# Three chained blocks on eight cores: one gated product moved ahead on VectorE, two more filler matmuls between score pairs

## The chip, the cores and the metric

The kernel runs on the 8 NeuronCores of one Trainium2 chip. The cores share nothing: each takes 2 of the 16 sequences. The metric is the device time of the slowest core in microseconds. Times are given as the median of several runs; a run's profile adds, for each core, the span from its first to its last instruction and TensorE's mean granted clock (1.00 is 2.4 GHz, 0.50 is 1.2 GHz).

## The reference, cut to what matters

The input x (16 sequences of 128 rows by 128 features) goes through four conditioned parts: a 16-head attention block with layer norm, a graph attention block, a third block with rotary attention beside a gated MLP, and a conditioned RMS norm. The change lies in the third block, whose reference is

```python
q, k, v, ff, ff_gate = split(units @ proj_in_w)        # 16 heads of 64; FF = 512
q, k = rotated(q), rotated(k)
score = einsum('bhsd,bhSd->bhsS', q * SCALE, k * SCALE) + attention_mask
attn = einsum('bhsS,bhSd->bhsd', softmax(score), v)
attn_out = concat(attn) @ attn_proj_w + attn_proj_b
ff_out = (ff * fused_gelu(ff_gate)) @ ff_proj_w + ff_proj_b
return hidden_states + attn_out + ff_out
```

The product `ff * fused_gelu(ff_gate)` is what is called the gated product below. It does not depend on the scores.

## The kernel before, in words

The program is written by hand: each engine has its own list of operations in a fixed order, and semaphores tie the lists together. All data stay on the core; SyncE issues the loads at the start and two stores at the end. `b` is the sequence (0 or 1), `r` a group of four of the 16 heads (0 to 3), so that one group fills one 128 by 512 PSUM bank.

In the third block TensorE first makes the projections: `project(b, j)` (L598), where j = 0 to 3 are queries and keys, 4 and 5 the values, 6 the gate (`ff_gate`) and 7 the other factor (`ff`). These results rotate through banks 1, 2 and 7. `rough(b, r)` (L645) makes approximate bf16 scores; VectorE's `maxima2(b, r)` (L1177, its work on L1186 and L1188) takes the row maxima of each of the group's four heads from them, and when four groups of a sequence are done, `shifts2(b)` (L1192 to L1207, five small dependent instructions) splits the negated maxima into three bf16 parts. TensorE's `shift_t(b)` (L659) turns them, ScalarE copies them (L1555).

`scores2_pair(b, p)` (L666, its matmuls on L681 and L684) then makes the exact transposed scores of groups 2p and 2p+1, shift included, into banks 2, 7, 1, 2, 7, 1, ... in this order. The first pair needs banks 2 and 7. Bank 2 was last used by `project(1, 6)`, which ScalarE's `gates(1)` (L1550) empties; bank 7 by `project(0, 7)`, which VectorE's `gated(0)` (L1209, its work on L1212) empties. The second pair needs bank 1, last used by `project(1, 7)` and emptied by `gated(1)`, and bank 2 again, emptied by `masked(0, 0)` (L1215, L1217), which adds the mask to the first group's scores. ScalarE takes the exponentials (L1560), `values2` (L689, L701) multiplies them with the values, VectorE divides by the sums (L1224, L1230), TensorE turns the results (L711) and applies the output weights (L725); `joined_mlp` (L715, L719) applies the MLP's output weights to the gated products of both sequences. A short chain of VectorE, GpSimd and DMA ends the program.

TensorE's list around the change (L834 to L846) is: `shift_t(0)`, `rough(1, 2)`, `rough(1, 3)`, `project(0, 7)`, `project(1, 7)`, `scores2_pair(0, 0)`, `busy(FILL["shift"], 3)`, `scores2_pair(0, 1)`, `shift_t(1)`, `values2(0, 0)`, `values2(0, 1)`, `scores2_pair(1, 0)`. `busy(n, into)` (L349 to L352) issues n filler ("junk") matmuls of 128 by 128 by 512 in bf16 on constant data into a bank that is not read; here it is bank 3, last read by `maxima2(0, 3)`, and it carries no wait. `FILL` (L50) holds n for each place.

VectorE's list (L1355 to L1366) is `maxima2(1, 0)` to `maxima2(1, 3)`, `shifts2(1)`, `gated(0)`, `gated(1)`, `masked(0, 0)` to `masked(0, 3)`. The waits that matter stand in these lines:

```python
def gated(b):
    dve.wait_ge(c_gel, b + 1)
    dve.wait_ge(c_pj[b], 8)          # project(b, 7) done
...
for m in (n, n + 1):                 # in scores2_pair
    if m < len(ST_BANK):
...
        pe.wait_ge(c_ff if j0 == 7 else c_gel, b0 + 1)
    else:
        pe.wait_ge(c_SM, m - len(ST_BANK) + 1)
```

Of the kernel before, what the change touches and what calls it, by code (L numbers as in the profile page):

```python
# [47 lines left out]
START = 6  # L48

FILL = {"units": 1, "rows": 3, "copies": 2, "graph": 2, "graph_exps": 8, "rotated_last": 3, "rotated": 4, "second_units": 2,  # L50
        "rough": 4, "shift": 1}


def columns(*pieces):
# [20 lines left out]
def build(nc, x, early, cond_r, w0, w1, wc, bc, cst_d, adj, w2, w_rest, masks, out):  # L75
    ctx = ExitStack()
    with ctx:
# [232 lines left out]
        def pj_bank(b, j):  # L310
            return bank[PJ_BANK[PJ_PLACE[b, j] % len(PJ_BANK)]]
# [554 lines left out]
        def _(dve):  # L866
# [310 lines left out]
            def maxima2(b, r):  # L1177
                half, c0 = r % 2, 4 * (r // 2)
                n = RG_ORDER.index((b, r))
                if n == 0:  # L1180
                    dve.wait_ge(d_mask, 16)
                if n >= 2:
                    b0, r0 = RG_ORDER[n - 2]
                    dve.wait_ge(c_jk[b0], 4 * r0 + 4)
                dve.wait_ge(c_G[b], r + 1)
                dve.memset(carrier[:, 2 * NB + 4 * b + r:2 * NB + 4 * b + r + 1], 0.0)  # L1186
                for c in range(4):
                    dve.tensor_tensor_reduce(junk[:, n % 2, c, :], bank[RG_BANK[b][r]][:, c * S:(c + 1) * S], mask_sb[:, 0, b, :],  # L1188
                                             1.0, -3e38, ALU.add, ALU.max, m2[:, b, half, c0 + c:c0 + c + 1])\
                        .then_inc(c_jk[b], 1)  # L1190

            def shifts2(b):  # L1192

                parts = nm2[:, b, :].rearrange("p (h n) -> p h n", h=2)
                dve.wait_ge(c_jk[b], 16)
                dve.wait_ge(s_const, 7)
                dve.tensor_scalar(parts[:, :, 0:8], m2[:, b, :, :], -1.0, None, ALU.mult).then_inc(c_nm, 1)
                dve.wait_ge(c_nm, 5 * b + 1)
                dve.scalar_tensor_tensor(out=mr2[:, b, 0, :, :], in0=m2[:, b, :, :], scalar=-1.0, in1=parts[:, :, 0:8],
                                         op0=ALU.mult, op1=ALU.subtract).then_inc(c_nm, 1)  # L1200
                dve.wait_ge(c_nm, 5 * b + 2)
                dve.tensor_copy(parts[:, :, 8:16], mr2[:, b, 0, :, :]).then_inc(c_nm, 1)
                dve.wait_ge(c_nm, 5 * b + 3)
                dve.tensor_tensor(mr2[:, b, 1, :, :], mr2[:, b, 0, :, :], parts[:, :, 8:16], ALU.subtract)\
                    .then_inc(c_nm, 1)
                dve.wait_ge(c_nm, 5 * b + 4)
                dve.tensor_copy(parts[:, :, 16:24], mr2[:, b, 1, :, :]).then_inc(c_nm, 1)  # L1207

            def gated(b):  # L1209
                dve.wait_ge(c_gel, b + 1)  # L1210
                dve.wait_ge(c_pj[b], 8)
                dve.scalar_tensor_tensor(out=ffT[:, b, :, :].rearrange("p c s -> p (c s)"), in0=pj_bank(b, 7)[:, :],  # L1212
                                         scalar=inv_s, in1=gel[:, b, :], op0=ALU.mult, op1=ALU.mult).then_inc(c_ff, 1)
# [141 lines left out]
            maxima2(1, 0)  # L1355
            maxima2(1, 1)
            maxima2(1, 2)
            maxima2(1, 3)
            shifts2(1)
            gated(0)  # L1360
            gated(1)

            masked(0, 0)
# [520 lines left out]
```

## Time and profile before

| what | us |
|---|---|
| median of 3 runs (lowest, highest) | 123.22 (122.74, 123.92) |
| the profiled execution | 123.02 |
| its span on the slowest cores (0 and 5) | 121.2 |
| its span on core 2 | 115.1 |
| its span on the other five cores | 119.6 to 121.1 |

All times inside the program are counted from the first instruction of the core named. The 1.8 us between the span of 121.2 us and the execution's 123.02 us lie before and after the instructions. The profile page divides the span into 40 slices, here of 3.03 us each.

### The profile page before, as it was taken

The numbers are of one execution on the slowest core, as the hardware profiler recorded it, in microseconds if no ns is written. First come the engines' busy times: TensorE is split into PE (matmuls) and PEld (weight loads), VectorE is DVE, ScalarE is ACT, GpSimd is POOL, SyncE is SP. The second block draws the span as 40 slices with busy tenths as digits, with TensorE's granted clock in tenths as the row PEclk, the third lists the DMA queues.
The fourth block names the chain that finished last, engine by engine and source line by source line (L and its number), as shares of the span: only waits on it lengthen the run. The fifth ranks groups of instructions, "written<-read, shape, count | busy, mean of one in ns | idle before, by whom it ended". The sixth has DMA issues, their size and how long they took to land.

```text
span 121.2 us, 2003 instructions; the slowest of 8 cores (115.1 to 121.2 us)
## 1 busy us (share of the span) xinstructions
PE 100.0 (82%) x717; PEld 75.7 (62%) x717; DVE 72.5 (60%) x262; ACT 52.8 (44%) x108; POOL 31.3 (26%) x57
## 2 busy tenths in 40 slices
PE   5549885779999884899979979999579999999930
PEld 2238554557447562598457447668458989999830
DVE  0424987931657999818709859968962423255432
ACT  4126685556233627130392575789513404132110
POOL 6302851721033254060602642550000000000110
PEclk9976999555569999555799999999985555999998
DMA  4799999810000000000000000000000000000001
GB/s 78 129 208 219 349 348 307 357 36 0 5 3 3 0 0 0 0 0 0 0 0 5 0 0 0 0 5 5 0 0 0 0 5 0 0 0 0 5 0 43
DMA packets 2030, 6.40 MB, mean 53 GB/s; under 512 B 226, under 2 KB 868, under 8 KB 1764
## 3 DMA queue, kind: packets, MB, share of 16 engines
q1 hardware_dynamic: 2020, 6.27, 18.2%
q8 instruction: 6, 0.10, 0.3%
q14 instruction: 4, 0.03, 0.1%
HBM read 6.14 MB, written 0.13 MB: 52 GB/s over the span
## 4 chain that ended last, share of the span: by engine, by line
PE 46%; DVE 20%; DMA 11%; issue 10%; SPq 4%; ACT 4%; POOL 2%; POOLq 1%; DVEq 0%
DMA w2raw<-in_w 11%; PE bank L681 6%; PE bank L701 6%; PE bank L465 3%; PE bank L719 3%; PE bank L638 3%; PE bank L567 2%; PE bank L625 2%; PE bank L621 2%; PE bank L547 2%; PE bank L725 2%; PE bank L629 2%; PE bank L453 2%; DVE xn L1140 2%; PE bank L622 2%
## 5 line engine op out<-in xcount | busy, mean ns | idle before, releaser
L352 PE MATMUL bank<-warm 128*128 128x512 bf16 x42 | 13.9, 447 | 1.3 <-POOL warm L1664 1.3
L1751 POOL TENSOR_TENSOR rs<-ms,neg_half 128x1 f32<-128x1 f32 x2 | 1.2, 582 | 36.9 <-DVE ms L1243 36.9
L1560 ACT ACTIVATE P<-P 128x512 f32<-128x512 f32 x8 | 4.9, 631 | 12.7 <-DVE P L1217 12.7
L681 PE MATMUL bank<-qkT 64*128 64x128 f32 x64 | 8.4, 390 | 2.1 <-DVE ffT L1212 1.8
L701 PE MATMUL bank<-V,P 128*128 128x65 f32 x64 | 9.3, 308 | 0.0
L701 PEld LDWEIGHTS bank<-V,P 128*128 128x128 f32 x64 | 9.1, 227 | 0.0
L1741 POOL TENSOR_TENSOR qkt<-rcos,rsin 128x256 f32<-128x256 f32 x8 | 6.2, 774 | 11.3 <-DVE rsin L1172 11.3
L1706 POOL TENSOR_TENSOR w2l<-w2raw,w2h 128x512 fp32r<-128x512 f32 x6 | 7.6, 1274 | 5.5 <-ACT w2h L1453 5.5
L1217 DVE TENSOR_TENSOR P<-bank,mask_sb 128x512 f32<-128x512 f32 x8 | 5.2, 686 | 6.4 <-PE bank L684 6.4
L681 PEld LDWEIGHTS bank<-qkT 64*128 64x128 f32 x64 | 7.0, 256 | 3.2 <-issue 2.7
L352 PEld LDWEIGHTS bank<-warm 128*128 128x128 bf16 x42 | 4.3, 109 | 5.5 <-issue 2.9
L1188 DVE CUSTOM_DVE_ANT_0 junk<-bank,mask_sb 128x128 f32<-128x128 f32 x32 | 7.2, 287 | 0.0
L383 PE MATMUL bank<-ut,w_sb 128*128 128x256 f32 x16 | 5.4, 498 | 1.6 <-DMA w_sb<-in_w 1.6
L1537 ACT ACTIVATE qkT<-bank 128x512 f32<-128x512 f32 x8 | 4.8, 597 | 3.7 <-PE bank L638 3.6
L1532 ACT ACTIVATE qkt<-bank 128x512 f32<-128x512 f32 x8 | 4.7, 598 | 3.4 <-PE bank L625 3.2
L899 DVE SCALAR_TENSOR_TENSOR pack<-bank,early_sb,rnd 128x256 fp32r<-128x256 f32 x8 | 3.8, 483 | 3.9 <-ACT rnd L1421 3.8
L621 PE MATMUL bank<-w2h,uTh 128*128 128x512 f32 x12 | 5.4, 452 | 0.8 <-ACT uTh L1526 0.8
L465 PE MATMUL bank<-P,V 128*32 128x128 f32 x64 | 4.8, 421 | 1.5 <-ACT P L1463 1.5
L1224 DVE RECIPROCAL rc<-bank 128x4 f32<-128x4 f32 x8 | 1.5, 182 | 7.7 <-PE bank L701 7.7
L961 DVE TENSOR_REDUCE m<-bank 128x4 f32<-128x512 f32 x8 | 5.0, 684 | 1.2 <-PE bank L393 1.2
L383 PEld LDWEIGHTS bank<-ut,w_sb 128*128 128x128 f32 x16 | 4.0, 260 | 2.7 <-DMA w_sb<-in_w 2.0
L1172 DVE TENSOR_TENSOR rsin<-qkt,cst_sb 128x128 f32<-128x128 f32 x16 | 5.5, 382 | 0.0
(225 smaller groups left out, 245.9 us busy)
## 6 DMA issues: line engine op xcount, KB each, us to landing
w2raw<-in_w SPq DMA_DIRECT2D x1, 1536.0 KB, 13.9
w_rest_sb<-in_w_rest SPq DMA_DIRECT2D x1, 1280.0 KB, 16.5
w_sb<-in_w SPq DMA_DIRECT2D x1, 576.0 KB, 5.6
w_sb<-in_w SPq DMA_DIRECT2D x1, 528.0 KB, 14.1
bc_sb<-in_bc SPq DMA_DIRECT2D x1, 454.0 KB, 8.4
adj_sb<-in_adj SPq DMA_DIRECT2D x1, 440.0 KB, 10.6
wc_sb<-in_wc SPq DMA_DIRECT2D x1, 320.0 KB, 9.6
cst_sb<-in_cst_d SPq DMA_DIRECT2D x1, 270.0 KB, 9.3
```

Of the source, the lines that this page charges most:

```text
L352: pe.matmul(bank[into][:, :], warm[:, 0:P], warm[:, :], start=True, stop=True)
L383: pe.matmul(qk_bank(n, c)[:, 0:NB * S], w0c("qk"[n])[:, c * P:(c + 1) * P], ut[:, :, :].rearrange("p b s -> p (b s)"), start=True, stop=Tr ...
L465: last = pe.matmul(bank[VT_BANK[b]][c * VW0:(c + 1) * VW0, r * S:(r + 1) * S], V0[:, b, G * r + c, :], P0[:, b, r, c * S:(c + 1) * S], sta ...
L621: pe.matmul(dst[:, :], uTh[:, b, :], w2h[:, cs], start=True, stop=False)
L681: pe.matmul(st_bank(b, 2 * p + h // 64)[:, c * S:(c + 1) * S], qkT[h:h + 64, b, 1, 4 * p + c, :], qkT[h:h + 64, b, 0, 4 * p + c, :], start ...
L701: last = pe.matmul(pv_bank(b, r)[:, c * (HD2 + 1):(c + 1) * (HD2 + 1)], P2[:, b, r, c * S:(c + 1) * S], V2[:, b, 2 * (c0 + c) + half, :], ...
L961: dve.tensor_reduce(m0[:, b, r, :], bank[S0_BANK[b][r]][:, :].rearrange("p (c k) -> p c k", c=NC0), AX, ALU.max).then_inc(a_max, 1)
L1172: last = dve.tensor_tensor(rsin[:, b, j % 2, :, x1:x1 + ROT // 2], src[:, :, x0:x0 + ROT // 2], cst("sin")[:, x1:x1 + ROT // 2].unsqueeze( ...
L1188: dve.tensor_tensor_reduce(junk[:, n % 2, c, :], bank[RG_BANK[b][r]][:, c * S:(c + 1) * S], mask_sb[:, 0, b, :], 1.0, -3e38, ALU.add, ALU. ...
L1217: dve.tensor_tensor(P2[:, b, r, :].rearrange("p (h q) -> p h q", h=G), st_bank(b, r)[:, :].rearrange("p (h q) -> p h q", h=G), mask_sb[:, ...
L1706: pool.tensor_tensor(w2l[:, cs], w2raw[:, cs], w2h[:, cs].bitcast(F32), ALU.subtract).then_inc(s_w2l, 1)
L1741: pool.tensor_tensor(qkt[:, b, j, :].rearrange("p (h d) -> p h d", d=HD2)[:, :, 0:ROT], rcos[:, b, j % 2, :, :], rsin[:, b, j % 2, :, :], ...
```

## The change

On VectorE `gated(0)` moves from behind `shifts2(1)` to ahead of `maxima2(1, 3)`. On TensorE three filler matmuls instead of one stand between the first and the second pair of scores. Nothing else differs.

```diff
-        "rough": 4, "shift": 1}
+        "rough": 4, "shift": 3}
...
             maxima2(1, 2)
+            gated(0)
             maxima2(1, 3)
             shifts2(1)
-            gated(0)
             gated(1)
```

## Rows read from the trace of the kernel before

**Rows 1.** The page: busy tenths of TensorE and granted clock, 40 slices, core 5.

```profile
PE   5549885779999884899979979999579999999930
PEclk9976999555569999555799999999985555999998
```

**Rows 2.** Spans and mean granted clock by core.

```profile
core 2: 115.1 us, clock 0.882
...
core 5: 121.2 us, clock 0.828
```

**Rows 3.** The page of core 2: granted clock in its 40 slices.

```profile
PEclk9999999955555999655599999999999999999995
```

**Rows 4.** Waits of TensorE on core 5, 84 to 100 us: total, times, longest.

```profile
PE bank L681 <- DVE ffT L1212: 1.8, 1, 1.8
```

**Rows 5.** Timeline of core 5's TensorE: start, duration, count [idle before <- releaser].

```profile
76.25 1.03 PE L352 MATMUL bank<-warm 128*128 128x512 bf16 x4
...
84.46 2.05 PE L629 MATMUL bank<-uT,w_rest_sb 128*128 128x128 f32 x16
88.27 0.49 PE L681 MATMUL bank<-qkT 64*128 64x128 f32 x4 [1.76 <-DVE ffT L1212]
...
89.56 0.25 PE L684 MATMUL bank<-mT,sel 64*128 64x128 bf16 x2
89.74 0.60 PE L352 MATMUL bank<-warm 128*128 128x512 bf16 x1
90.65 0.80 PE L681 MATMUL bank<-qkT 64*128 64x128 f32 x4 [0.30 <-DVE P L1217]
```

**Rows 6.** Timeline of core 5's VectorE, the same columns.

```profile
85.58 0.06 DVE L1186 MEMSET carrier<- 128x1 f32 x1
...
86.51 0.17 DVE L1197 TENSOR_SCALAR nm<-m 128x16 bf16<-128x16 f32 x1
...
87.43 1.28 DVE L1212 SCALAR_TENSOR_TENSOR ffT<-bank,gel 128x512 f32<-128x512 f32 x2
89.81 1.29 DVE L1217 TENSOR_TENSOR P<-bank,mask_sb 128x512 f32<-128x512 f32 x2 [1.10 <-PE bank L684]
```

**Rows 7.** Timeline of core 5's ScalarE.

```profile
83.76 1.09 ACT L1550 ACTIVATE gel<-bank 128x512 f32<-128x512 f32 x2
84.73 0.29 ACT L1555 ACTIVATE mT<-bank 128x128 bf16<-128x128 f32 x1
```

**Rows 8.** Timeline of core 2's TensorE.

```profile
88.11 0.49 PE L681 MATMUL bank<-qkT 64*128 64x128 f32 x4 [1.75 <-DVE ffT L1212]
...
90.50 0.49 PE L681 MATMUL bank<-qkT 64*128 64x128 f32 x4 [0.84 <-DVE P L1217]
...
109.56 1.16 PE L725 MATMUL bank<-w_rest_sb,OT 128*128 128x128 f32 x8 [0.69 <-ACT OT L1565]
```

**Rows 9.** Three stretches of core 5: busy time by engine, PEclk, DMA.

```profile
90.65:97.04 6.39, 6.39 (x41) 5.88 (x41) 2.35 (x5) 2.62 (x5) 0.00 (x0) 0.50 0.00 0
97.04:105.67 8.63, 8.63 (x61) 8.09 (x60) 2.50 (x6) 1.82 (x3) 0.00 (x0) 0.63 0.01 2
105.67:116.84 11.17, 10.48 (x101) 9.87 (x100) 5.06 (x17) 2.91 (x5) 0.55 (x1) 1.00 0.01 1
```

**Rows 10.** The same three stretches of the work on core 2.

```profile
90.50:93.92 3.42, 3.42 (x41) 3.20 (x41) 2.25 (x5) 2.54 (x5) 0.00 (x0) 1.00 0.00 0
93.92:99.55 5.63, 5.63 (x61) 5.38 (x61) 2.50 (x6) 1.91 (x4) 0.00 (x0) 1.00 0.01 3
99.55:110.72 11.17, 10.48 (x101) 9.87 (x100) 5.06 (x17) 2.90 (x5) 0.55 (x1) 1.00 0.01 1
```

**Rows 11.** Timeline of core 6's TensorE, the end of its first pair.

```profile
86.71 0.49 PE L681 MATMUL bank<-qkT 64*128 64x128 f32 x4 [1.75 <-DVE ffT L1212]
...
88.00 0.33 PE L684 MATMUL bank<-mT,sel 64*128 64x128 bf16 x2
```

**Rows 12.** A stretch of core 5 ahead of the change's place.

```profile
60.00:72.00 12.00, 10.14 (x55) 6.45 (x54) 7.37 (x24) 7.54 (x15) 3.97 (x6) 1.00 0.00 1
```

## The prediction

> **What bounds the kernel now.** I read the page's slices first. On core 5 TensorE is busy in nearly every slice of the last third, so the end of the program is TensorE's own work, and its granted clock stands at full speed from slice 21 on, except for four slices at 0.5 and one at 0.8, from about 90 to 103 us [rows 1]. Then the spans by core: core 2 does the same work in 115.1 us where core 5 needs 121.2 [rows 2]. The slices of core 2 show why: it has no low stretch in the last third [rows 3]. The chip has made the experiment for us, and core 2 is the control.
>
> The waits and the timeline of TensorE say what comes ahead of the fall. Two projections end at 84.46 + 2.05 = 86.51 us; then TensorE stands idle for 1.76 us until the first pair of scores at 88.27, and the engine it waits for is VectorE with the first gated product [rows 4, 5]. The pair takes until 89.81. One filler matmul follows, there is a last wait of 0.30 us for VectorE's mask, and the second pair starts at 90.65; filler and pair already run at the low clock (0.60 us for the filler, 0.80 instead of 0.49 us for the first four score matmuls) [rows 5]. From there to TensorE's last matmul core 5 takes 6.39 + 8.63 + 11.17 = 26.19 us [rows 9] and core 2 3.42 + 5.63 + 11.17 = 20.22 us [rows 10]. The difference, 5.97 us, is the price of the low clock; the third stretch, at full clock on both, is equal to the hundredth.
>
> **The move of the gated product.** Nothing is added or removed on VectorE; one instruction changes place. VectorE starts `maxima2(1, 3)` at 85.58, the shifts at 86.51, and the two gated products at 87.43, which end at 88.71 [rows 6]. So from 85.58 it has 3.13 us of work, and the first product, half of 1.28 us with some overlap (about 0.68 for one), ends at 88.11. TensorE starts 0.16 us later, at 88.27. What has the product to wait for at its new place? The gate's activation ended at 83.76 + 1.09 = 84.85 [rows 7]. `project(0, 7)` is the first half of the sixteen matmuls that start at 84.46, so it ends at about 85.5 to 85.6 [rows 5]. VectorE comes free at 85.58, so it waits 0 to 0.2 us; I take 0.1. The product then runs from 85.7 to 86.4, and the first pair can start at 86.5, when `project(1, 7)` ends anyway. Its other needs are met: the shifts of the first sequence are copied by 84.73 + 0.29 = 85.02 and bank 2 is empty by 84.85 [rows 7]. The idle 1.76 us ahead of the first pair go to about nothing.
>
> That isn't yet the gain, for the second pair has its own conditions. It needs the second gated product and the mask of group 0, and VectorE still does its 3.13 us of work first: 85.58 + 0.1 + 3.13 = 88.8. Before, the mask of group 0 started only at 89.81, after an idle 1.10 us, because the pair's scores came late [rows 6]. Now these are there at 86.5 + 1.54 = 88.05, and the mask starts at once, at 88.9. That is 0.9 us earlier, and so the second pair starts at 90.65 - 0.9 = 89.75. The bounds of this term: 1.1 us if VectorE doesn't wait at all (its whole idle time), and 0.1 us if the product had to wait for the end of both projections at 86.5 (0.8 us more than I take). What is late next is VectorE, and TensorE now idles in another place, between the pairs.
>
> What the product is moved past: the maxima of group 3 and the shifts of sequence 1 come some 0.8 us later, until 88.2. Their readers are `shift_t(1)`, which stands behind the second pair, and the copy behind it; both are needed long after. ScalarE's first exponential waits for the mask, which is earlier. No DMA and no GpSimd work is moved or passed.
>
> **The filler matmuls.** Four of them run in 1.03 us at full clock [rows 5], so each added one costs 0.2 us of TensorE's time, and three end by about 88.05 + 0.7 = 88.75. The second pair cannot start before 89.75, so the two added ones lie wholly in the idle time: I cost them at nothing. They are in the way only if the cover is gone: 0.4 us at full clock. At the low clock, by the single 0.60 us of [rows 5], three take at most 1.8 us, against 1.7 us between the first pair's end and the second's start. Below nothing they are worth what they do for the clock. With them the longest idle time of TensorE is some 1.0 us instead of 1.76.
>
> **The clock.** No row prices whether the clock stays, so it is bounded: 0 us if it falls as before, 5.97 us if it never does [rows 9, 10]. I take 5.97, by these rows. Seven cores fell and each had the same 1.75 us idle; on core 6 the fall came at the very end of the pair, the last two matmuls taking 0.33 instead of 0.25 us [rows 5, 11]. Core 2 had the idle 1.75 us too, then 0.84 us ahead of the second pair, and stayed at full clock [rows 8]. So the fall is a near thing even with 1.76 us of idle and only a short pair and one filler behind it. With the idle time cut to 1.0 us in one piece, dense projections directly ahead of the pair and 0.65 us of filler behind it, TensorE does clearly more between 84 and 91 us than before. And between 60 and 72 us core 5 kept the full clock with 12.00 - 10.14 = 1.86 us idle in scattered pieces [rows 12]. Behind the second pair core 2's TensorE has a single idle stretch, 0.69 us at 108.9, ahead of its last eight matmuls [rows 8], which did no harm.
>
> **The sum.** The profiled execution took 123.02 us with a span of 121.2; the median of the runs is 123.22, 0.2 more. 121.2 - 0.9 - 5.97 = 114.3 us of span, and 123.02 - 6.87 = 116.15. Core 2 checks it: 115.1 - 0.9 = 114.2, with a start of the stage 0.16 us earlier than core 5. Forecast: 116.2 us, 5.7% below the median.
>
> **Rivals.**
>
> *The low stretch stays, on one core at least.* The metric is the slowest of eight, so one core that falls is enough. For it: all but one of the eight fell before, at moments that differ among them, and 1.0 us of idle remains. Against it: core 2 [rows 3, 8]. Then only the 0.9 us are won: 123.02 - 0.9 = 122.1 us. Chance 0.10.
>
> *The fall comes later or lasts less on the worst core*, in the stretch after the second pair. If it loses only the part of the first of the three stretches (6.39 - 3.42 = 2.97 us) or only that of the second (8.63 - 5.63 = 3.00), the time is 116.2 + 3.0 = 119.2 us. For it: low stretches in slices 7 to 10 and 16 to 18 show other lengths [rows 1]. Against it: TensorE hardly pauses there. Chance 0.06.
>
> *The fall comes earlier, ahead of the first pair, and the filler is in the way.* This is the one on the other side. The pair takes 1.54 us at full clock and, by the ratio of the first stretches (6.39 / 3.42 = 1.87), 2.9 us at the low one: 86.5 to 89.4. Three fillers at 0.60 us bring it to 91.2, and the second pair starts there, 0.55 us later than before, all the rest still at the low clock: 123.6 us; if the stretch lasts a slice longer, half of 3.0 us is added: 125.1. It decides from the point where the clock falls before 88 us. Against it: TensorE is without a pause from 72 us to that point [rows 1]. Chance 0.03, half of it over 1%.
>
> *All cores at full clock together meet a limit of the die.* All eight cores would be dense to the end. Against it: slices 20 to 28 of cores 5 and 2, some 27 us, are dense at a clock of 9 [rows 1, 3]. At the worst it takes back the 5.97 us: 122.1. Chance 0.01, counted with the first rival.
> The Trainium skill ("TensorE: Matmul & The Clock Gate", Part 1: The HAM clock gate) says that a die takes its clock down to 13/16 once three of its cores run dense matmuls. By that page the 20.22 us would take 20.22 x 16/13 = 24.9, an estimate of about 120.9 us for this rival. The trace so far does not agree: the granted clock is 1.00 in the dense stretches on both cores.
>
> **How the numbers follow.** The forecast has 0.80, the first rival and the die's limit 0.11, the later fall 0.06, the earlier one 0.03. The forecast's own range is 115.3 (0.2 us more on the move and a fast sample; single runs differed by up to 1.2 us, 122.74 to 123.92) to 117.3. As the nearest rival lies at 119.2 with 0.06, I let the range reach to 118.2, and to 115.0 below. A measurement of this kernel can tell about 1% from no change. Faster by over 1%: 0.80 + 0.06 = 0.86. Within 1%: the 0.11 of the first rival and the die's limit and some of the earlier fall, 0.12. Slower: the rest of it, 0.02.
>
> **What would show it.** In the profile after: the wait of L681 for L1212 is gone or under 0.2 us; L1212 stands in two single pieces about 2.5 us apart on VectorE; the second pair starts 3.1 to 3.3 us after the first, behind a wait for L1217 of about 1 us; the granted clock is 1.0 on all cores from 60 us to the last matmuls; TensorE needs 20.2 us from the second pair to its last matmul; all spans lie at 113 to 115 us. A clock of 0.5 in slices 30 to 34 of any core would make the prediction wrong; so would a VectorE stall ahead of L1212 of over 0.5 us.

## The result and the profile after

The changed kernel took 117.73 us (median of 4 runs, 117.16 to 118.09) and the kernel before 123.5 us (122.74 to 123.92): a ratio of 0.952, with an interval of 0.944 to 0.961. Forecast were 116.2 us and a range of 115.0 to 118.2. Runs in which one die ran at a lower clock than the other, or which took over 1.5% more than the fastest of the same kernel, are left out of all ratios below, while medians are of all runs.

The spans by core, of the profiled execution of the changed kernel (117.97 us):

```profile
core 0: 113.6 us, clock 0.907
core 1: 113.9 us, clock 0.878
core 2: 113.0 us, clock 0.884
core 3: 113.5 us, clock 0.907
core 4: 116.2 us, clock 0.859
core 5: 114.4 us, clock 0.879
core 6: 113.8 us, clock 0.885
core 7: 113.6 us, clock 0.884
```

Before, core 2 was alone at 115.1 us [rows 2]. Now all cores but one lie at 113.0 to 114.4, and core 4 stands out. The granted clock in the 40 slices of the page, first of core 4, then of core 0 (113.6 us):

```profile
PEclk9999999755558998555898559999999999999996
```

```profile
PEclk9999999975559999955579999999999999999998
```

The four slices of 5 in the last third [rows 1] are gone on both. Core 4 has a low stretch that core 0 lacks, in slices 22 to 24; it lies between 62.9 and 69.7 us after the start. TensorE's timeline on core 4 (start, duration, count), against [rows 5]:

```profile
86.36 2.05 PE L629 MATMUL bank<-uT,w_rest_sb 128*128 128x128 f32 x16
88.46 0.49 PE L681 MATMUL bank<-qkT 64*128 64x128 f32 x4
...
90.17 0.59 PE L352 MATMUL bank<-warm 128*128 128x512 bf16 x2 [0.16 <-issue]
91.56 0.49 PE L681 MATMUL bank<-qkT 64*128 64x128 f32 x4 [0.79 <-DVE P L1217]
```

The wait for the gated product is gone: the projections end at 88.41 and the pair starts at 88.46. (The first of the three fillers has no record, hence the 0.16 us that is put down to nothing.) The second pair starts 3.15 us after the projections' end; before it was 90.65 - 86.51 = 4.14. VectorE on the same core, against [rows 6]:

```profile
87.44 0.08 DVE L1188 DVE_READ_ACCUMULATOR2_ANT m<- 128x1 f32 x1
87.63 0.69 DVE L1212 SCALAR_TENSOR_TENSOR ffT<-bank,gel 128x512 f32<-128x512 f32 x1
88.24 0.28 DVE L1188 CUSTOM_DVE_ANT_0 junk<-bank,mask_sb 128x128 f32<-128x128 f32 x1
...
90.04 0.17 DVE L1207 CAST nm<-mr 128x16 bf16<-128x16 f32 x1
90.12 0.69 DVE L1212 SCALAR_TENSOR_TENSOR ffT<-bank,gel 128x512 f32<-128x512 f32 x1
90.73 1.28 DVE L1217 TENSOR_TENSOR P<-bank,mask_sb 128x512 f32<-128x512 f32 x2
```

L1212 is the gated product, L1188 the row maxima, L1217 the mask. The first product starts 0.11 us after the last read of `maxima2(1, 2)` has ended (87.44 + 0.08 = 87.52), and the two products are 2.49 us apart. The masks follow without a pause, where VectorE had been idle for 1.10 us. And two stretches of core 4 (busy time of PE, PEld, DVE, ACT, POOL, then PEclk): the one near 64 us, and from the second pair to TensorE's last matmul.

```profile
62.90:69.70 6.80, 6.80 (x23) 5.05 (x23) 4.34 (x15) 1.22 (x3) 2.38 (x4) 0.50 0.01 2
91.56:111.78 20.22, 19.53 (x201) 18.45 (x201) 9.82 (x28) 7.35 (x13) 0.55 (x1) 1.00 0.01 2
```

The last one takes 20.22 us: to the hundredth the time of core 2 before [rows 10], against the 26.19 of [rows 9].

What the stretch near 63 us costs can be read from core 6 (113.8 us) of the same execution, whose clock is that of core 4 but for this stretch. Both start `project(0, 0)` with this line, and the second line is the last projection on core 6:

```profile
61.42 0.47 PE L621 MATMUL bank<-w2h,uTh 128*128 128x512 f32 x1 [0.84 <-ACT uTh L1526]
...
83.90 2.05 PE L629 MATMUL bank<-uT,w_rest_sb 128*128 128x128 f32 x16
```

Core 6 is done with the projections at 85.95 us and core 4 at 88.41, 2.46 us later; their spans differ by 2.4 us.

### The profile page after: what moved, and what is told of

It is laid out like the page before. It is cut to its first block, busy times and chain, and to the rows that moved or that the text cites. A ratio compares the mean times of both kernels' runs of the same rounds, so it can differ in the third digit from the quotient of the medians.

```text
span 116.2 us, 2002 instructions; the slowest of 8 cores (113.0 to 116.2 us)
## 1 busy us (share of the span) xinstructions
PE 97.3 (84%) x714; PEld 73.0 (63%) x719; DVE 71.8 (62%) x262; ACT 52.8 (45%) x108; POOL 31.3 (27%) x57
## 4 chain that ended last, share of the span: by engine, by line
PE 51%; DVE 17%; issue 10%; DMA 9%; ACT 6%; SPq 3%; POOL 1%; POOLq 1%; DVEq 0%
DMA adj_sb<-in_adj 9%; PE bank L701 5%; PE bank L567 4%; PE bank L352 4%; PE bank L465 3%; PE bank L638 3%; PE bank L681 3%; PE bank L621 3%; PE bank L625 3%; PE bank L629 3%; PE bank L622 3%; PE bank L547 2%; PE bank L725 2%; PE bank L719 2%; PE bank L453 2%
## 5 line engine op out<-in xcount | busy, mean ns | idle before, releaser
L701 PE MATMUL bank<-V,P 128*128 128x65 f32 x64 | 7.6, 273 | 0.0
L701 PEld LDWEIGHTS bank<-V,P 128*128 128x128 f32 x64 | 7.5, 192 | 0.0
L1188 DVE CUSTOM_DVE_ANT_0 junk<-bank,mask_sb 128x128 f32<-128x128 f32 x32 | 7.3, 286 | 0.0
L621 PE MATMUL bank<-w2h,uTh 128*128 128x512 f32 x12 | 6.2, 520 | 0.8 <-ACT uTh L1526 0.8
L1217 DVE TENSOR_TENSOR P<-bank,mask_sb 128x512 f32<-128x512 f32 x8 | 5.1, 685 | 2.7 <-PE bank L684 2.7
L681 PE MATMUL bank<-qkT 64*128 64x128 f32 x64 | 6.0, 304 | 0.8 <-DVE P L1217 0.8
L681 PEld LDWEIGHTS bank<-qkT 64*128 64x128 f32 x64 | 5.1, 187 | 1.7 <-DVE ffT L1212 1.3
L1165 DVE TENSOR_TENSOR rcos<-qkt,cst_sb 128x256 f32<-128x256 f32 x8 | 3.3, 418 | 4.2 <-ACT qkt L1532 4.2
L638 PE MATMUL bank<-early_sb,qkt 128*128 128x128 f32 x32 | 5.4, 296 | 0.3 <-ACT qkT L1537 0.3
```

Source lines behind the costliest of these rows:

```text
L621: pe.matmul(dst[:, :], uTh[:, b, :], w2h[:, cs], start=True, stop=False)
L638: last = pe.transpose(bank[TR_BANK[b]][:, c * S:(c + 1) * S], qkt[:, b, j, c * P:(c + 1) * P], ident)
L681: pe.matmul(st_bank(b, 2 * p + h // 64)[:, c * S:(c + 1) * S], qkT[h:h + 64, b, 1, 4 * p + c, :], qkT[h:h + 64, b, 0, 4 * p + c, :], start ...
L701: last = pe.matmul(pv_bank(b, r)[:, c * (HD2 + 1):(c + 1) * (HD2 + 1)], P2[:, b, r, c * S:(c + 1) * S], V2[:, b, 2 * (c0 + c) + half, :], ...
L1217: dve.tensor_tensor(P2[:, b, r, :].rearrange("p (h q) -> p h q", h=G), st_bank(b, r)[:, :].rearrange("p (h q) -> p h q", h=G), mask_sb[:, ...
```

## The experiments

Three things were to be told apart: how much comes from the clock and how much from the order; what the fillers do; and why the slowest core came 1.5 us later than forecast.

**The move alone**, an edit against the changed kernel.

```diff
-        "rough": 4, "shift": 3}
+        "rough": 4, "shift": 1}
```

> The move alone, one filler as before. Theory (the idle time of 1.76 us ahead of the first pair made the clock fall; without it the clock stays, whatever the filler): same as the changed kernel, 117.7 us within 0.6, TensorE idle for about 1.2 us between the pairs, no low clock from 75 us to the last matmul on any core, the second pair 3.2 us after the first. Rival (the added fillers hold the clock): low clock behind the first pair on several cores, 121 to 123 us.

Measured: 117.15 us, ratio 0.943 (0.935 to 0.950). The second pair after the single filler, on core 1:

```profile
87.05 0.39 PE L352 MATMUL bank<-warm 128*128 128x512 bf16 x1
88.66 0.49 PE L681 MATMUL bank<-qkT 64*128 64x128 f32 x4 [1.22 <-DVE P L1217]
```

TensorE idles for 1.22 us and the clock stays: of the 32 core spans of the four runs none is over 118 us. (In such counts a span over 118 us stands for a clock that fell late and stayed low. It is a rough mark: in the profile before, the cores that fell took 119.6 us and more, but in the next run a core without a late fall took 118.4.) With the order changed, the two added fillers bring nothing that can be seen.

**The fillers alone**, the gated product at its old place: an edit against the kernel before, as are the next two.

```diff
-        "rough": 4, "shift": 1}
+        "rough": 4, "shift": 3}
```

> The three fillers alone, the gated product at its old place. Theory: the fillers come behind the idle time and mostly behind the fall, so most cores fall near 89 to 90 us as before: 123.3 us within 0.6. Rival (the fillers hold the clock): no fall, 118.6 us, and the second pair starts 2.4 us after the first.

Measured: 119.95 us, ratio 0.963 (0.952 to 0.974). Both expectations missed. The clock still falls on some cores, but not for long. Core 2 (115.9 us), page and TensorE's timeline:

```profile
PEclk9999999965569999755599999999998599999995
```

```profile
87.43 0.49 PE L681 MATMUL bank<-qkT 64*128 64x128 f32 x4 [1.75 <-DVE ffT L1212]
...
88.97 1.46 PE L352 MATMUL bank<-warm 128*128 128x512 bf16 x3
90.36 0.80 PE L681 MATMUL bank<-qkT 64*128 64x128 f32 x4
...
91.05 0.74 PE L681 MATMUL bank<-qkT 64*128 64x128 f32 x4
...
91.69 0.69 PE L681 MATMUL bank<-qkT 64*128 64x128 f32 x4
...
92.27 0.44 PE L681 MATMUL bank<-qkT 64*128 64x128 f32 x4
```

The fillers run low (1.46 us for three, where core 3 of the same execution, at full clock, takes 0.82), and inside the second pair the score matmuls go from 0.80 back to 0.44 us. Before, the clock fell at the same place on seven cores and stayed low for four slices and more on each. Here it falls on three cores (0, 2 and 5) and is low for about one slice on each. So three fillers directly behind the fall cut the low stretch short; my theory had them only as cover.

On core 2 such a fall costs 1.4 us: the second pair starts 2.93 us behind the first where core 3 has 2.38, and from there to the last matmul it takes 21.09 us instead of 20.22. The slowest core of this execution is none of these three but core 3, at 118.4 us: its clock did not fall late, but it has a low stretch near 63 us like that of core 4 above. The 119.95 us are therefore no measure of the late falls alone.

**Five fillers, and none, with the old order.**

```diff
-        "rough": 4, "shift": 1}
+        "rough": 4, "shift": 5}
```

> The kernel before with five fillers between the pairs, order unchanged. Three gave 119.95 us with low stretches of 3.4 us on some cores. Theory (fillers directly behind the idle time bring the clock back soon, more of them make falls rarer still): 118.8 to 119.6 us, the cost being 0.1 to 0.2 us of delay of the second pair at full clock. Rival (the fillers run at the low clock on a core that fell, 0.43 us each, and delay its second pair by about 1 us): 120.5 to 121 us.

Measured: 119.9 us, ratio 0.967 (0.960 to 0.974): no better than three, and above my range. In its profile four cores fell late (2, 4, 5 and 7), each for about one slice. All five fillers then run partly low and push the second pair, which on core 7 starts 3.73 us behind the first, where core 3 above had 2.38:

```profile
89.29 2.32 PE L352 MATMUL bank<-warm 128*128 128x512 bf16 x5
91.54 0.80 PE L681 MATMUL bank<-qkT 64*128 64x128 f32 x4
```

```diff
-        "rough": 4, "shift": 1}
+        "rough": 4, "shift": 0}
```

> The kernel before with no filler between the pairs, order unchanged. Theory (a filler behind the fall decides how long the clock stays low, and one is too few to matter): low for 13.7 us on most cores as before, 123.5 us within 0.6. Rival (the single filler did shorten the stretch or spare some cores): 124.5 us or more, stretches of 17 us.

Measured: 123.94 us, ratio 0.995 (0.985 to 1.005). The single filler of the kernel before did nothing measurable. The slowest core of the profiled execution, 120.6 us, shows the old picture. Core 1, at 117.7 us (the second line), has no late fall, but the low stretch near 63 us:

```profile
PEclk9999999955589999555899999999975555999998
PEclk9999999855558998555897559999999999999995
```

**The move without any filler**, against the changed kernel.

```diff
-        "rough": 4, "shift": 3}
+        "rough": 4, "shift": 0}
```

> The move, with no filler between the pairs: TensorE's idle time is not removed but moved behind the first pair, 1.4 to 1.7 us in one piece. Theory in its strict form (one idle piece of that length makes it fall): some cores fall at 90 to 92 us, slowest core 121 to 122.5 us. Rival (what counts is also how dense TensorE is just before and after, and here the projections and the pair run without a pause): no core falls, 117.7 us.

Measured: 122.14 us (121.36 to 122.77), as the strict form says. TensorE on core 5, 120.2 us:

```profile
88.69 0.47 PE L681 MATMUL bank<-qkT 64*128 64x128 f32 x4
...
90.77 0.76 PE L681 MATMUL bank<-qkT 64*128 64x128 f32 x4 [1.55 <-DVE P L1217]
...
91.36 0.81 PE L681 MATMUL bank<-qkT 64*128 64x128 f32 x4
```

The idle time is only at another place, 1.55 us behind the pair, and the clock falls again: 19 of 32 core spans are over 118 us. In the profile four cores fell late, three of them for about three slices and one (core 1) for one, without any filler behind it. Beside the move alone the difference is one filler matmul in an otherwise idle 1.55 us, and it is worth 5 us. In the old order the same filler is worth nothing; my reading, not tested by itself, is that there it follows an idle 1.75 us instead of shortening it.

**Fillers in the idle time itself, nothing moved**, against the kernel before.

```diff
             project(1, 7)
+            busy(8, 3)
             scores2_pair(0, 0)
```

> The kernel before with eight fillers between the last projection and the first pair, so that TensorE is busy in its idle 1.76 us, and nothing moved. Theory: the clock is worth 6.0 us by itself and stays; the second pair starts as late as before (2.4 us after the first), so 123.4 - 6.0 = 117.4 plus the spread of the slowest core, 118.0 to 119.2 us. Rival (the gain comes from the earlier start of the pairs, the clock falls anyway for another reason): 123.4 us.

Measured: 118.09 us, ratio 0.951 (0.944 to 0.957). Core 5 of it, where the added line makes L1217 L1218:

```profile
87.33 1.89 PE L352 MATMUL bank<-warm 128*128 128x512 bf16 x8
89.26 0.49 PE L681 MATMUL bank<-qkT 64*128 64x128 f32 x4
...
91.64 0.49 PE L681 MATMUL bank<-qkT 64*128 64x128 f32 x4 [0.52 <-DVE P L1218]
```

No core falls, and the pairs start as late as before (2.38 us apart, the projections' end over 4 us back). So the clock by itself brings 123.94 - 118.09 = 5.85 us (5.3 to 6.9 by the ratio's interval), and the order the rest, 118.09 - 117.15 = 0.94 to the move alone on the same chip. The intervals of these two ratios overlap, but the median core spans of the two runs, 114.95 and 114.1 us, differ by nearly as much.

**Half the move**, against the kernel before.

```diff
             maxima2(1, 3)
+            gated(0)
             shifts2(1)
-            gated(0)
```

> The kernel before with gated(0) moved only ahead of shifts2(1), behind maxima2(1, 3), one filler. TensorE's idle 1.76 us are split: about 0.8 us ahead of the first pair and 0.6 to 0.7 us behind its filler. Theory (the clock falls on one long idle piece with too little around it; the second pair's start is set by VectorE either way): no fall, and the same time as the changed kernel, within 0.4 us. Rival (the sum of idle time around the pair counts, wherever it lies): falls on some cores, 120 to 122 us.

Measured: 116.8 us (five runs 116.30 to 117.69, a sixth 124.99, in which all four cores of one die have a mean clock of 0.75 to 0.84); the changed kernel on the same chip (next paragraph) 117.11. Of the 40 core spans of the five none is over 118 us. Core 2:

```profile
85.89 0.49 PE L681 MATMUL bank<-qkT 64*128 64x128 f32 x4 [0.72 <-DVE ffT L1212]
...
88.27 0.49 PE L681 MATMUL bank<-qkT 64*128 64x128 f32 x4 [0.52 <-DVE P L1217]
```

The idle time is split into 0.72 us ahead of the pair and 0.52 behind its filler; the sum, 1.24, is near the single 1.22 of the move alone, and in neither profile is there a low stretch that begins at the pairs. Both the longest piece and the sum are smaller here than in the kernels whose clock fell, so the run doesn't tell which of the two counts.

**The slowest core.** The changed kernel again, on the chip of this and the next two:

> The changed kernel again, beside the next ones on one chip. Theory: 117.7 us within 0.6; no low clock between 75 us and the last matmuls; the slowest core, 115.5 to 116.8 us of span, is one with a low stretch near 63 us or a longer one before, which the change doesn't touch; the median core is at 113.8.

Measured: 117.11 us (116.42 to 117.83). Of its 48 core spans none is over 118 us; of the 88 of the kernel before on the same chip 51 are. That kernel's median there is 123.43 us, but one of its eleven runs took 117.5 us, with no core over 115.6: where no clock falls, the old order gives about what it gave with the eight fillers. The changed kernel's median core is at 113.9, its slowest, as a mean over the six runs, at 115.2, a little below the expectation. In the profile the slowest is core 7, 114.8 us, and it alone has a low slice near 63 us:

```profile
PEclk9999999855557999555699599999999999999999
```

Then three fillers in TensorE's wait at 61 us, added to the changed kernel:

```diff
             graph_t(1, 1)
+            busy(3, 2)
             project(0, 0)
```

> The changed kernel with three more fillers at another place, between graph_t(1, 1) and project(0, 0), where TensorE waits 0.84 us for ScalarE at about 61 us. Theory (what keeps the slowest core 2 us above the median is the low stretch near 63 us that some core shows): no core has it, the slowest span is 114.6 to 115.2, the time 0.8 to 1.3 us below the changed kernel. Rival (the slowest core is late for another reason, its loads or the stretches before 57 us): no difference within 0.4 us.

Measured: 116.16 us (116.02 to 116.69). TensorE on its slowest core, 6, at 114.3 us:

```profile
60.60 0.54 PE L555 MATMUL bank<-early_sb,ex 128*120 128x128 f32 x3 [0.57 <-ACT ex L1514]
60.98 0.81 PE L352 MATMUL bank<-warm 128*128 128x512 bf16 x3
61.98 0.47 PE L621 MATMUL bank<-w2h,uTh 128*128 128x512 f32 x1 [0.19 <-ACT uTh L1527]
```

The slowest core, as a mean over the runs, is at 114.4 instead of 115.2 us, while the median core moves by 0.3 (113.6 against 113.9), and no core of its profile shows a low stretch near 63 us. The time is 0.95 us less, as the theory asked for. One profile of eight cores would be thin evidence for the stretch, but the others agree: in the four of kernels with the move and a filler behind the pair but none at 61 us (the changed kernel twice, the move alone, and the better order below) it appears on 5 of 32 cores, and the slowest core of each execution is one of them; in the three with the fillers at 61 us it appears on none of 24.

**A better order, and both**, against the changed kernel.

```diff
             gated(0)
+            gated(1)
             maxima2(1, 3)
-            shifts2(1)
-            gated(1)
-
             masked(0, 0)
             masked(0, 1)
+            shifts2(1)
```

> The changed kernel with both gated products ahead of maxima2(1, 3) and the first two masks ahead of shifts2(1), so that the second pair's last condition is met at about 88.9 instead of 89.75 us on the clock of the kernel before. Theory (after the change VectorE's order bounds the second pair, at full clock): 0.7 to 0.9 us less than the changed kernel, TensorE's wait between the pairs nearly gone. Rival (TensorE or ScalarE further on bounds, the wait only moves to shift_t(1) or to the values): within 0.3 us of it.

Measured: 116.18 us (115.68 to 117.40), 0.93 less than the changed kernel beside it. The two ranges overlap, but the median core went from 113.9 to 113.1 too. TensorE no longer waits for VectorE between the pairs; core 2:

```profile
88.28 0.82 PE L352 MATMUL bank<-warm 128*128 128x512 bf16 x3
89.19 0.49 PE L681 MATMUL bank<-qkT 64*128 64x128 f32 x4
```

With the fillers at 61 us as well:

> The changed kernel with both extras: three fillers at about 61 us and the masks ahead of the shifts. Theory (the two act at different places and add): 0.9 us less from the order and 0.9 from the slowest core, 115.2 to 115.6 us, no low clock near 63 us on any core. Rival (they overlap, both only trim the slowest core): 116.1 us.

Measured: 116.76 us, ratio 0.942 (0.936 to 0.948), outside both expectations. By that the parts don't add, but this was another chip than theirs, the one on which the move alone had 117.15. So once more:

> The kernel with both extras again, which came at 116.76 us on another chip than its two parts (116.16 and 116.18). Theory (the parts add, and the first run met cores with long low stretches ahead of 40 us by chance): 115.3 to 115.8 us. Rival (they don't add, the slowest core's stretches before 60 us now set the time): 116.1 to 116.8 us again.

Measured: 115.85 us, ratio 0.936 (0.930 to 0.942), on a third chip, 0.05 above the theory's range. The two results differ by 0.9 us for one kernel. In the first one's profile two cores have low slices before 60 us for longer than the others and are its slowest (114.9 and 115.0 us). Whether that is the chip or chance stays open; but both ratios lie below the changed kernel's 0.952, and the second one's interval doesn't reach its own (0.944 to 0.961).

## Why the prediction was right, and where it missed

**The clock** was the main term, 5.97 us, read from one core that had kept it. It measured 26.19 - 20.22 = 5.97 in the profile after, and 5.85 by the eight fillers in the idle time, where nothing was moved. This was shown, not only argued.

**The move.** Foretold: VectorE waits 0.1 us for `project(0, 7)`, the pair starts with the projections' end, the second pair 0.9 us earlier behind VectorE, TensorE idle for about 1.0 us between. Measured: 0.1, 0.05 us after the end, 0.99 and 0.79 us.

**The fillers** cost nothing, as forecast: they end before VectorE lets the second pair go. What I gave them to do for the clock was mis-sized in both directions. With the move the two added ones are not needed (117.15 us without them), but the last one is (122.14). Without the move they alone bring 3.7%, for the low stretches behind them were short. The prediction had a shorter fall as a rival, at 3.0 us, but left it to chance and not to the fillers; on the core read above it cost 1.4 us.

**The sum** was 1.5 us short. The step that failed is "The sum" itself: it carried core 5's time over as if that core stayed the slowest, took core 2 as its check, and put nothing for the spread among the eight cores. (The 0.2 us by which the median lay over the profiled execution are named there but not added either.) On core 5 it held: 114.4 us of span against 114.3 forecast. But the metric is the slowest of eight, and with the 6 us gone from the late stage another core is last, one whose clock fell once more at 62.9 us. Its projections ended at 88.41 instead of 86.51 us; 121.2 - 5.97 - 0.99 + 1.9 = 116.1, and 116.2 was measured. Beside core 6 of the same execution this stretch alone costs 2.46 us.

Two of the signs that the prediction named were missed with it: a clock of 1.0 on all cores from 60 us on, and all spans at 113 to 115 us. No core of the profile before has such a stretch; with no filler and the old order two have it, at 117.7 and 117.8 us, hidden behind the core at 120.6 that fell late. The fillers at 61 us show the size: 117.11 to 116.16 us, the slowest core 0.8 us lower in the mean, of which 0.3 are the median core's too. What sets the slowest core where no such stretch appears stays open; in the half move's profile that core, at 115.8 us, has none.

That the measured 117.73 us lies inside the range is in part luck. The forecast's own range ended at 117.3; it was let out to 118.2 for a rival that did not come.

**The rivals.** No core kept the late low stretch, and none had it earlier or later. The die's limit did not come: core 4's granted clock is 1.00 from 69.7 us to its last matmul, its last 20.22 us included, while the other seven cores run the same dense work. By the rule of the Trainium skill that I had weighed ("TensorE: Matmul & The Clock Gate", Part 1: The HAM clock gate) these 20.22 us would have taken an estimated 24.9 us; the trace does not agree with it.

## What to carry to other kernels

Read the granted clock core by core before costing an order of instructions: a core that kept its clock prices it for all, and what an engine waits for ahead of a fall tells which instruction to move. An idle time of TensorE can be worth filling or shortening even where nothing behind it waits, and the filler belongs into the idle piece rather than behind it: eight in it gave 118.09 us here, three and five behind it 119.95 and 119.9. When the metric is the slowest of many cores, forecast the spread too: removing a common loss promotes whichever core has a rarer one.

## What the runs showed that I had not expected

Whether the clock falls turns on little: with 1.55 us of idle TensorE 19 of 32 core spans are over 118 us, with 1.22 us behind one filler none of 32. It is also chance: the kernel before fell on seven of eight cores in its profile, and on none in one run of eleven on another chip. How long the clock stays low depends on what TensorE does right behind the fall, not only on its being busy. With one filler and then score and value matmuls it stayed low for four slices and more, although TensorE was busy for 6.39 of 6.39 and 8.63 of 8.63 us [rows 9]; with three or five fillers it was low for about one slice in all seven falls seen. Why the two kinds of work differ in this was not tried, and one short fall without any filler (core 1 of the move without fillers) shows that the fillers are not the only way to it.
